# Reordering one step of a graph layer's pipeline: chunk sum before chunk weights, suffix matrix before products, bias copy before the second relu, x loads before y stores

## What was changed

It moves calls within the steps of five engines and leaves every operation as it is. TensorE sums the chunk before (`aggregate`) ahead of this chunk's weights. ScalarE takes the carry rows at the head of the step, copies the chunk sum and seeds the first layer after the first relu, and copies the second layer's bias ahead of the second relu. VectorE makes the suffix matrix ahead of the products. GpSimd adds halves and pairs back to back, the row gather after them. The sync engine loads x ahead of storing y. The marking of edge types, 15 pieces in steps 0 to 14 before, is spread over steps 2, 12, ... 142.

```diff
--- before.py
+++ after.py
@@ -52,6 +52,7 @@
 PIECES = -(-SL // 512)
 TYPE_PIECES = 16
 TROW = SLOTS // TYPE_PIECES
+TYPE_STEPS = [10 * k - 8 for k in range(1, TYPE_PIECES)]
 SUM_BANKS = (1, 4, 5, 6)
 assert SINGLE + PAIRED + ALONE == NG + 1
 assert TROW * TYPE_PIECES == SLOTS
@@ -339,14 +340,14 @@
 
             def step(g, ns, late):
                 before, g4 = g.plus(-1), g.plus(4)
-                if g.i is None and 0 < g.at and g.at + 1 < TYPE_PIECES:
-                    type_load(g.at + 1)
+                if g.at - 1 in TYPE_STEPS[:-1]:
+                    type_load(TYPE_STEPS.index(g.at - 1) + 2)
                 for n in ns:
                     src_store(n)
+                if not past(g4):
+                    x_load(g4, size(g4))
                 if g.at > 0:
                     y_store(before, size(before))
-                if not past(g4):
-                    x_load(g4, size(g4))
                 for n in late:
                     agg_store(n)
                 if g.i is None and g.at == NG + 1 - ALONE:
@@ -576,9 +577,9 @@
                     ns = ()
                 for n in ns:
                     add_halves(Idx(n))
+                    add_pairs(Idx(n))
                     if n + A_LEAD < NCH:
                         src_gather(Idx(n + A_LEAD))
-                    add_pairs(Idx(n))
                 while slots_done < min(2 * NCH, 2 * (k + 1) + (k + 1) // 6):
                     (slot_scatter if slots_done < NCH else slot_gather)(Idx(slots_done % NCH, None, 8))
                     slots_done += 1
@@ -687,28 +688,27 @@
 
             def step(g, ns, late):
                 before, g1, g2, g3 = g.plus(-1), g.plus(1), g.plus(2), g.plus(3)
-                if not past(g1):
-                    seed(g1, 1, size(g1))
+                for n in late[0:1]:
+                    carry_rows(n)
                 if g.at > 0:
                     deviation(before, size(before))
                 seed_z(g, 1, size(g))
                 if not past(g1):
                     relu(g1, 0, size(g1))
+                for n in late[0:1]:
+                    aggregate_copy(n)
+                if not past(g1):
+                    seed(g1, 1, size(g1))
                 if g.at > 0:
                     normalise(before, 0, size(before))
-                for n in late[0:1]:
+                    normalise(before, 1, size(before))
+                for n in late[1:2]:
                     carry_rows(n)
-                if g.at > 0:
-                    normalise(before, 1, size(before))
                 if not past(g1):
+                    seed_z(g1, 0, size(g1))
                     relu(g1, 1, size(g1))
-                    seed_z(g1, 0, size(g1))
-                for n in late[0:1]:
-                    aggregate_copy(n)
                 if not past(g2):
                     seed(g2, 0, size(g2))
-                for n in late[1:2]:
-                    carry_rows(n)
                 if not past(g3):
                     high_x(g3, 0, size(g3))
                     high_x(g3, 1, size(g3))
@@ -1025,20 +1025,19 @@
                 if more:
                     low_h(g1, 0, size(g1))
                 add_x(g, 1, size(g))
+                for n in ns:
+                    suffix_matrix(ea, n)
                 for n in ns[0:1]:
                     chunk_messages(n)
                 if more:
                     low_h(g1, 1, size(g1))
-                if len(ns) > 1:
-                    suffix_matrix(ea, ns[0])
-                    chunk_messages(ns[1])
+                for n in ns[1:2]:
+                    chunk_messages(n)
                 statistics(g, 1, size(g))
-                if g.i is None and g.at + 1 < TYPE_PIECES:
-                    mark_types(g.at + 1)
+                if g.at in TYPE_STEPS:
+                    mark_types(TYPE_STEPS.index(g.at) + 1)
                 before_moments(g)
                 moments(g, size(g))
-                for n in ns[-1:]:
-                    suffix_matrix(ea, n)
 
             mark_runs()
             scan_forward()
@@ -1212,13 +1211,13 @@
                 g1, g3 = g.plus(1), g.plus(3)
                 if not past(g1):
                     layer1(g1, 0, size(g1))
+                for n in late[0:1]:
+                    aggregate(n)
                 for n in ns[0:1]:
                     chunk_weights(n)
                 layer2(g, 1, size(g))
                 if not past(g1):
                     layer1(g1, 1, size(g1))
-                for n in late[0:1]:
-                    aggregate(n)
                 if not past(g3):
                     transpose_x(g3, 0, size(g3))
                     transpose_x(g3, 1, size(g3))
```

## The computation

```python
N, d, R, E, blocks = 100000, 256, 16, 25000, 64        # dst is sorted
def rgcn(x, W, root, bias):                            # W: [16, 64, 4, 4]
    out = x @ root + bias
    for r in range(16):
        mask = edge_type == r
        s = segment_sum(x[src] * mask[:, None], dst, N)
        h = s / maximum(segment_sum(mask, dst, N), 1)[:, None]
        out += einsum('nbi,bio->nbo', h.reshape(N, 64, 4), W[r]).reshape(N, d)
    return out
z = x + rgcn(relu(rgcn(x, W1, root1, bias1)), W2, root2, bias2)
y = (z - mean(z)) / sqrt(var(z) + 1e-5)                # over the 256 columns
```

## Baseline

| what | us |
|---|---|
| median of three runs | 2457.54 |
| profiled execution, its time / its span | 2458.44 / 2456.3 |
| TensorE matmul busy over the span | 2339.2 (95%) |
| VectorE busy | 2285.4 (93%) |
| ScalarE busy | 1891.9 (77%) |
| GpSimd busy | 1575.3 (64%) |
| TensorE / VectorE / ScalarE busy from 800 to 1500 us | 696.19 / 672.99 / 649.96 of 700 |
| one step around 1000 us (weight load of the chunk's weights at 1002.25 and at 1009.77) | 7.52 |
| TensorE, from the chunk sum's first matmul (1005.45) to the first transpose (1005.88) | 0.43 |

### One profiled run, no edit

How to read it: one execution, slowest core, us unless ns; L and a number is a source line. 1 busy time by engine, 2 the same in 40 slices (tenths; PEclk the granted TensorE clock), 3 DMA queues, 4 the chain that set the end, 5 groups by cost and what they waited for, 6 DMA issues and landing times.

```text
span 2456.3 us, 48345 instructions
## 1 busy us (share of the span) xinstructions
PE 2339.2 (95%) x13864; PEld 1963.5 (80%) x13864; DVE 2285.4 (93%) x5593; ACT 1891.9 (77%) x4364; POOL 1575.3 (64%) x1614
## 2 busy tenths in 40 slices
PE   1699999999999999999999999889999999999997
PEld 1377888888887788888888888778888888888886
DVE  6699999999998899999999999979999999999997
ACT  0488999999998899999999999756666666666665
POOL 0466666666665666666666666557777777777775
PEclk8899999999999999999999999999999999999999
DMA  6387566666677765566665566545555555554442
GB/s 123 91 248 227 190 194 194 189 199 194 190 189 169 179 197 189 190 197 194 193 197 190 189 193 198 174 145 155 154 158 155 154 152 152 151 149 145 141 131 63
DMA packets 229982, 422.52 MB, mean 172 GB/s; under 512 B 48642, under 2 KB 153346, under 8 KB 229448
## 3 DMA queue, kind: packets, MB, share of 16 engines
q1 hardware_dynamic: 177656, 323.30, 44.2%
q0 software_dynamic: 51200, 94.10, 13.1%
q10 hardware_dynamic: 864, 2.01, 0.6%
HBM read 248.54 MB, written 181.85 MB: 175 GB/s over the span
## 4 chain that ended last, share of the span: by engine, by line
PE 35%; POOL 34%; issue 26%; DVE 2%; DMA 1%; ACT 0%; POOLq 0%; ACTq 0%; SPq 0%; DVEq 0%
PE psum L1288 14%; POOL work L515 8%; POOL slot_ix L515 8%; POOL node_slot L520 8%; PE psum L1321 7%; POOL work L569 5%; POOL work L559 4%; PE psum L1174 4%; PE psum L1312 3%; PE psum L1275 2%; PE psum L1302 2%; PE psum L1277 2%; DMA rel_sb<-in_rel 1%; PE psum L1193 1%; PE psum L1162 0%
## 5 line engine op out<-in xcount | busy, mean ns | idle before, releaser
L1162 PE MATMUL psum<-root_hi,ht_lo 128*128 128x256 f32 x1568 | 495.0, 316 | 13.2 <-ACT psum L647 13.1
L999 DVE SCALAR_TENSOR_TENSOR work<-work,psum 128x1024 f32<-128x1024 f32 x400 | 486.5, 1216 | 0.5 <-PE psum L1174 0.5
L559 POOL TENSOR_TENSOR work<-work 128x512 f32<-128x512 f32 x200 | 207.7, 1039 | 410.8 <-DVE work L999 410.7
L1162 PE MATMUL psum<-root_lo,ht_hi 128*128 128x256 f32 x1568 | 437.5, 279 | 0.0
L1162 PE MATMUL psum<-root_hi,ht_hi 128*128 128x256 f32 x1568 | 436.6, 278 | 0.0
L667 ACT ACTIVATE zg<-zg,nb_d,rs_d 128x256 f32<-128x256 f32 (+1 forms) x784 | 425.6, 591 | 0.7 <-DVE nb_d L866 0.7
L1288 PE MATMUL psum<-root_sb,work 128*128 128x256 f32 x1600 | 380.5, 381 | 3.8 <-ACT work L760 3.8
L1162 PEld LDWEIGHTS psum<-root_hi,ht_lo 128*128 128x128 f32 x1568 | 295.4, 188 | 78.0 <-ACT psum L647 57.2
L1148 PE MATMUL psum<-xt_hi,root_lo 128*128 128x512 f32 (+1 forms) x784 | 311.0, 397 | 19.3 <-DVE xt_lo L826 15.7
L1288 PEld LDWEIGHTS psum<-root_sb,work 128*128 128x128 f32 x1600 | 289.7, 191 | 35.4 <-ACT work L760 4.0
L1148 PE MATMUL psum<-xt_hi,root_hi 128*128 128x512 f32 (+1 forms) x784 | 310.6, 396 | 0.0
(11 more groups left out here) (115 smaller groups left out, 5542.9 us busy)
## 6 DMA issues: line engine op xcount, KB each, us to landing
xg<-in_x SPq DMA_DIRECT2D x195, 512.0 KB, 4.8
out_y<-zg SPq DMA_DIRECT2D x195, 512.0 KB
src_rows<-work SPq DMA_DIRECT2D x200, 128.0 KB, 3.9
agg<-work SPq DMA_DIRECT2D x200, 128.0 KB, 3.9
work<-src_rows SPq DMA_DIRECT2D x200, 128.0 KB, 2.2
work<-agg SPq DMA_DIRECT2D x200, 128.0 KB, 2.1
trow<-typ_slots SPq DMA_DIRECT2D x16, 600.0 KB, 5.7
work<-in_x,src_sb POOLq DMA_INDIRECT x200, 4.6
```

Source lines behind the costliest of these rows:

```text
L559: nc.gpsimd.tensor_tensor(four[:, :, 0:2], four[:, :, 0:2], four[:, :, 2:4], ALU.add).then_inc(ea.half, 1)
L999: nc.vector.scalar_tensor_tensor(out_ap, four, scalar, w_ap, op, ALU.mult).then_inc(e.prod, 1)
L1162: last = nc.tensor.matmul(psum[0:m, ZB, a * D:(a + 1) * D], part[:, b, j, t * m:(t + 1) * m], root[:, j, :], start=False, stop=(a == 1 and ...
```

## Measured

New time over old: 1.0152, so slower.

After the change the kernel takes 2494.21 us (median of four runs, 2490.82 to 2495.29), the kernel before on the same chip 2456.90 us. The ratio is 1.0152, with a 95% interval of 1.0134 to 1.0169: 37 us slower. The time lies in the stated range and on the stated side, but the forecast rise was 17.5 us and the measured one is more than twice that.

What follows compares the result with a forecast made beforehand. The prediction took TensorE as the limit in the steps of one chunk, VectorE close behind. It summed 2457.5 + 24 (new wait, net of the bias copy) - 6 (marks) = 2475 us, range 2445 to 2500.

Steps and rivals of the forecast that it cites:

- The change acts in the 186 steps of one chunk each: Steps 7.52 us apart: TensorE is the limit with hardly a hole, VectorE close behind; the change takes effect there.
- the carry rows at the head of ScalarE's step: ScalarE, start of step: they wait for GpSimd, are about as tight and can only add time; no size given.
- The bias copy ahead of the relu takes TensorE's hole away: TensorE's 0.17 us wait for ScalarE's bias copy goes: at most 0.12 to 0.17 us a step, about 28 us.
- A new wait for the relu's low part, +0.13 us a step: TensorE waits about 0.25 us for VectorE's low part, less 0.12 won back: +24 us over 186 steps.
- The reason for that wait: chunk sum, suffix matrix and products on VectorE's path: Chunk sum delays the second layer 0.43 us; then suffix matrix 0.60, products about 1.20; low part ends at 1007.8.
- about as tight: Said of ScalarE's second relu behind the bias copy: it can only add time; no size given.
- Marks of edge types spread out, -6 us: Marks take 1.07 us each and lengthened 15 steps in a row; spread out, 0.4 us of each is absorbed.
- x loads and the second stage give nothing: x loads go out a few tenths of a us earlier, counted as nothing; the second stage is untouched.
- strongest way to the other side: VectorE's low part comes 0.25 us earlier, TensorE runs without the hole; with the marks, near 2430 us; chance of faster 0.25.

## Afterwards

### Why the prediction had the side right and the size wrong

The kernel went from 2456.9 to 2494.2 us, and 21.9 of the 37 us are lost in seven steps, those that carry two chunks: together they grew from 67.5 to 89.4 us. The main cause is one call on ScalarE. The change put the copy of the second carry rows ahead of the second layer's bias copy and the second relu. These rows come from the products of the same step through GpSimd's two additions, so ScalarE stood idle about 3.1 us in a step while TensorE waited for the bias and VectorE for the relu. With that call put back alone the seven steps took 71.4 us and the kernel was 20 us slower than before, not 37. With that move made in the kernel before, together with the chunk sum copy of the same seven steps, these took 90.6 us and the kernel became 25 us slower.

Point by point:

- **"The change acts in the 186 steps of one chunk each".** This was the step that failed most. The prediction looked at the long steady stretch and priced nothing for the seven steps of two chunks, where 21.9 us were lost. It named the carry rows at the head of ScalarE's step, which wait for the chunk before, and passed over the second carry rows, which wait for the same step's chunk. The diff showed the danger: a wait on data that start in this step, moved ahead of work on which the other engines depend.
- **The bias copy ahead of the relu takes TensorE's hole away.** Right in the trace: after the change TensorE's second-layer matmuls started right behind the transposes. What it gave was spent at once by the next term.
- **A new wait for the relu's low part, +0.13 us a step.** Right in place, high in size. It came from a low part 0.25 us later than TensorE wants it, less 0.12 us that the bias copy gives back. TensorE waited 0.19 us for the low part in the middle of the second layer, and the step went from 7.527 to 7.600 us, +0.073, or 13.6 us over 186 steps where the prediction had 24.
- **The reason for that wait: chunk sum, suffix matrix and products on VectorE's path.** Wrong. With the suffix matrices put back behind the moments the step stayed at 7.600 us, and VectorE only idled 0.35 us for the second relu. With the first-layer seed put back at the head of ScalarE's step it fell to 7.517. What set the step was ScalarE's list between the two relus, 3.77 us of chunk sum copy, seed, four normalisations and bias copy without a gap. The prediction had called the second relu "about as tight" and did not add its list up. It also took 0.60 us for the suffix matrix, which took 0.34 in the new place.
- **Marks of edge types spread out, -6 us.** Wrong: 0. The prediction read 1.07 us a mark from a mean that holds one of 1.54 us; the others took 1.03. Before, a mark of 1.03 us in each of 15 steps in a row lengthened the step from 7.53 to 8.35 us, by 0.82. Spread out, each lengthened two steps together by 0.83 (8.69 and 7.34 against 7.60 twice). More of each mark was absorbed, 0.52 us in place of 0.21, but the marks themselves had grown to 1.35 us: with GpSimd's two additions back to back, the second one now ran as the mark began. That this growth ate the gain isn't shown. With the suffix matrices put back a mark took 1.10 us and still cost 0.84; with the first-layer seed put back it took 1.42 and cost 0.59.
- **x loads and the second stage give nothing.** Right within 2 us: the scattered waits were 14.0 us before and 13.6 after, and from step 193 on the kernel took 860.4 and 862.1 us.

The forecast sum was thus +24 and -6; the measured one is +21.9 for the second carry rows and what else the steps of two chunks hold, +13.6 for the steps of one chunk, 0 for the marks, and 1.7 behind step 192. In the steps of one chunk the prediction was 10 us too high and on the marks 6 us too low, and these two nearly cancelled, so what it priced came out close by luck, and the seven steps that it left out make the miss. That the steps of one chunk become longer was forecast for the wrong reason. The prediction's strongest way to the other side, a time near 2430 us, lay outside its own range, and no run came near it: the best step of one chunk with the new order in place took 7.517 us, against 7.527 before.

### What to carry to other kernels

When calls are reordered, check each moved wait against where its data start: a wait for data of the same step must not stand ahead of work that other engines need now, even if it does so in only seven of 196 steps. Price each variant of a step in a pipeline with a prologue or a doubled tail, not the steady one alone. And when a list stands behind another engine's result, add up every engine's list between its two fixed points, ScalarE's too at 76% busy over the span: here the least busy of the three lists set the step.

### What the runs showed of the hardware

Two operations of VectorE took longer where one of GpSimd's additions overlapped them in the records. The suffix matrix (128x128, two inputs) overlapped one in 196 of 200 cases of the kernel before, with medians of 0.62 to 0.74 us; in the other four it took 0.31 to 0.32, and after the change, where no addition overlapped it, 0.34 in 197 of the 198 before 1620 us. The mark of edge types (96x1600) took 1.03 us beside nothing or a gather, and 1.35 in the 15 cases where the second addition was still running as it began. The Trainium skill ("SBUF — State Buffer", section "Who interferes with whom") says that a VectorE instruction with two SBUF inputs contends with a GpSimd instruction that reads SBUF, and that a tensor_scalar can contend when it enters a two-port mode. The traces agree with that where the addition was already running. The marks that began with about 0.51 us of it left took 1.35 us, with 0.58 left 1.42 (first-layer seed put back), with 0.25 left 1.10 (suffix matrices put back): each ended 0.84 to 0.85 us after the addition did. In the kernel before, 28 matrices began with more than 0.25 us of an addition left, and each ended 0.15 to 0.16 us after it. With the matrices put back, seven began with only 0.12 to 0.13 us left and took 0.32, no longer than alone.

It isn't the whole story. In 166 of the 196 cases before, the addition began 0.46 to 0.77 us into the matrix, later than a matrix takes alone, and the matrix took 0.62 us all the same; behind what it waited isn't shown. The shorter matrix is where VectorE's lower busy time comes from (0.28 us times 200 is 56 us; the busy times fell by 30 net), and it shortened no step of one chunk, since VectorE did not set it.

In all seven steps of two chunks TensorE stood idle for 2.1 us, and behind six of these gaps its granted clock fell to 1.2 GHz for a short time; it averaged 0.89 over that stretch. It was 1.00 before, where TensorE's gaps there were 1.2 us at most, and 1.00 again with the second carry rows back. The two matmuls of a chunk sum, recorded with 0.59 us elsewhere, took 1.05 behind these six gaps. That is part of the 21.9 us, but a small one: counted between VectorE's first sums with x, the one step behind a gap without a fall took 12.59 us, and the five behind a fall 12.63 to 13.11, where a step took 9.78 us before. By these numbers the clock's share is about 2 us in all, an estimate.
